# In the last batch's last slots, FFN sums and one p_lo chunk move to VectorE, and the FFN's product moves ahead of the last pair

## The edit

In slots 4 to 7 of the last batch VectorE sums the FFN's units, with one fused instruction for each (multiply by w2 and add to fg) instead of GpSimd's two. For the pairs of slots 5 to 7 of that batch VectorE makes the low part of chunk 2 as well as that of chunk 0, and GpSimd those of chunks 1, 3 and 4. In the output's last group the FFN's product is issued between pairs 6 and 7; in the last batch the group starts as soon as pair 6 has been read, and only pair 7's products wait for pair 7.

```diff
--- before.py
+++ after.py
@@ -54,6 +54,20 @@
 
 
     LOW_POOL, LOW_DVE = (1, 2, 3, 4), (0,)
+
+
+    LATE_SLOT = 4
+    LATE = PAIRS * (NB - 1) + LATE_SLOT + 1
+    LATE_POOL, LATE_DVE = (1, 3, 4), (0, 2)
+
+    def low_pool(g):
+        return LATE_POOL if g >= LATE else LOW_POOL
+
+    def low_dve(g):
+        return LATE_DVE if g >= LATE else LOW_DVE
+
+    def late(n, slot):
+        return n == NB - 1 and slot >= LATE_SLOT
 
 
     O_PAIRS = [range(0, 3), range(3, 6), range(6, PAIRS)]
@@ -282,9 +296,10 @@
 
 
         def low_there(g, c):
-            if c in LOW_POOL:
-                return p_lo_pool, len(LOW_POOL) * g + LOW_POOL.index(c) + 1
-            return p_lo_done, len(LOW_DVE) * g + LOW_DVE.index(c) + 1
+            done, more = min(g, LATE), max(g - LATE, 0)
+            if c in low_pool(g):
+                return p_lo_pool, len(LOW_POOL) * done + len(LATE_POOL) * more + low_pool(g).index(c) + 1
+            return p_lo_done, len(LOW_DVE) * done + len(LATE_DVE) * more + low_dve(g).index(c) + 1
 
 
         def stat_steps(tiles):
@@ -439,11 +454,11 @@
                 at = {(kind, which): k for row in table.values() for kind, which, k, _, _ in row}
                 for slot in range(PAIRS):
                     for c in range(CH):
-                        if c == 0 and CH - 1 in LOW_POOL:
+                        if c == 0 and CH - 1 in low_pool(PAIRS * n + slot):
                             p_low(PAIRS * n + slot, slot, CH - 1)
-                        if c - 1 in LOW_POOL and not (last and slot + 1 >= PAIRS):
+                        if c - 1 in low_pool(PAIRS * n + slot + 1) and not (last and slot + 1 >= PAIRS):
                             p_low(PAIRS * n + slot + 1, slot + 1, c - 1)
-                        for u in ffn_at(slot, c):
+                        for u in () if late(n, slot) else ffn_at(slot, c):
                             if u == 0 and not first:
                                 pool.wait_ge(job_done, at["O", -1] + 1)
                                 pool.sem_inc(pool_on, 1)
@@ -659,6 +674,12 @@
                 s = slice(c * 512, (c + 1) * 512)
                 dve.wait_ge(p_hi_done, CH * g + c + 1)
                 V.tensor_tensor(p_lo[:, p % 2, s], p32[:, p % 2, s], p_hi[:, p % 2, s], ALU.subtract).then_inc(p_lo_done, 1)
+
+            def ffn_late(n, u):
+                k = FFN_STEPS * n + 2 * u - 1
+                dve.wait_ge(relu_done, INNER * n + u + 1)
+                dve.wait_ge(ffn_step, k)
+                V.scalar_tensor_tensor(fg[:, :], fr[:, u % 2, :], w2s[:, u:u + 1], fg[:, :], ALU.mult, ALU.add).then_inc(ffn_step, 2)
 
             def y_norm(g, p, h):
                 src, b = y_bank[h][:, 0:TT * VW].rearrange("p (i d) -> p i d", d=VW), p % 2
@@ -704,7 +725,7 @@
                     if slot == 1 and not last:
                         normalise(n + 1)
                     for c in range(CH):
-                        if c == 0 and CH - 1 in LOW_DVE:
+                        if c == 0 and CH - 1 in low_dve(PAIRS * n + slot):
                             p_low(PAIRS * n + slot, slot, CH - 1)
                         if c == 0 and not (last and slot + 2 >= PAIRS):
                             max_rows(n, slot + 2)
@@ -714,7 +735,7 @@
                             y_norm(PAIRS * n + slot, slot, 0)
                         if not (last and slot + 3 >= PAIRS):
                             maxes(PAIRS * n + slot + 3, slot + 3, c)
-                        if c - 1 in LOW_DVE and not (last and slot + 1 >= PAIRS):
+                        if c - 1 in low_dve(PAIRS * n + slot + 1) and not (last and slot + 1 >= PAIRS):
                             p_low(PAIRS * n + slot + 1, slot + 1, c - 1)
                         for job in table[slot, c]:
                             before = None
@@ -723,6 +744,8 @@
                             if job[:2] == ("O", -1):
                                 before = o_before(job_base(n, False), False) + 1
                             read(n, *job, before=before)
+                        for u in ffn_at(slot, c) if late(n, slot) else ():
+                            ffn_late(n, u)
 
             def epilogue():
                 y_norm(PAIRS * NB - 1, PAIRS - 1, 1)
@@ -743,7 +766,7 @@
                 mm(o, lh, rl, False, False)
                 return mm(o, ll, rh, False, stop)
 
-            def job(n, first, kind, which, k, h, bank, x_read=None, y_read=None, o_read=None):
+            def job(n, first, kind, which, k, h, bank, x_read=None, y_first=None, y_read=None, o_read=None):
                 dst = job_bank[bank]
                 if positive(k - 1):
                     pe.wait_ge(job_read, k - 1)
@@ -773,16 +796,18 @@
                         last = nc.tensor.transpose(dst[:, i * P:(i + 1) * P], y32[:, which % 2, i, :], id32[:, :])
                 elif kind == "O":
                     pairs = O_PAIRS[which]
-                    pe.wait_ge(job_read, y_read)
+                    pe.wait_ge(job_read, y_read if y_first is None else y_first)
                     for p in pairs:
+                        if which < 0 and p == pairs[-1]:
+                            pe.wait_ge(ffn_step, FFN_STEPS * n)
+                            pe.wait_ge(w_hi_done, 7)
+                            for half in range(2):
+                                mm(dst[:, half * HALF:(half + 1) * HALF], wout[:, half, :], fg[:, :], False, False)
+                        if p == pairs[-1]:
+                            pe.wait_ge(job_read, y_read)
                         s = slice(p * C, (p + 1) * C)
                         last = three(dst[:, :], w_hi[:, 3, s], w_lo[:, 3, s], yT[:, p, 0, :], yT[:, p, 1, :],
-                                     p == pairs[0], which >= 0 and p == pairs[-1])
-                    if which < 0:
-                        pe.wait_ge(ffn_step, FFN_STEPS * n)
-                        pe.wait_ge(w_hi_done, 7)
-                        for half in range(2):
-                            last = mm(dst[:, half * HALF:(half + 1) * HALF], wout[:, half, :], fg[:, :], False, half == 1)
+                                     p == pairs[0], p == pairs[-1])
                 elif kind == "R":
                     pe.wait_ge(job_read, o_read)
                     for i in range(TT):
@@ -903,8 +928,10 @@
                         pv(n, first, PAIRS * n + slot, slot, c)
 
             def epilogue():
+                done = listing(False, True)
+                y_first = job_base(NB - 1, False) + done.index(("Y", PAIRS - 2)) + 1
                 for j in numbered_epilogue():
-                    job(NB - 1 if j[0] == "Y" else NB, False, *j, y_read=j[2], o_read=j[2])
+                    job(NB - 1 if j[0] == "Y" else NB, False, *j, y_first=y_first, y_read=j[2], o_read=j[2])
 
             batches(pe, prologue, body, epilogue)
```

## The program it belongs to

```python
xn = layernorm(x)                                   # x: 8 batches x 512 x 128
q, k, v = xn @ w_q, xn @ w_k, xn @ w_v              # 16 heads of 64
a = softmax(causal(q @ k.T / 8))
attn = (a @ v) @ w_o
s = xn @ Win + bin_                                 # 512 x 64
h = relu(s[..., None] * W1 + b1)                    # 16 units for each of the 64
ffn = (einsum('btmh,mh->btm', h, W2) + b2) @ Wout + bout
out = x + attn + ffn
```

## Where the time went without the edit

| | before |
|---|---|
| median of three runs | 640.36 us (639.57 to 641.77) |
| the profiled execution | 640.24 us |
| span in its trace | 638.5 us |
| busy: TensorE (PE) | 585.7 us, 92% |
| busy: VectorE (DVE) | 570.7 us, 89% |
| busy: ScalarE (ACT) | 538.3 us, 84% |
| busy: GpSimd (POOL) | 462.4 us, 72% |

### Its profile

The page is one execution under the profiler, slowest core; times in us unless marked ns, Lnnn a source line. Parts: engine busy times, 40 slices in busy tenths (PEclk is TensorE's granted clock), DMA queues, the critical chain, the costliest instruction groups (busy, mean ns, idle before and its releaser), DMA issues.

```text
span 638.5 us, 22051 instructions
## 1 busy us (share of the span) xinstructions
PE 585.7 (92%) x7696; PEld 430.0 (67%) x7696; DVE 570.7 (89%) x1821; ACT 538.3 (84%) x1043; POOL 462.4 (72%) x532
## 2 busy tenths in 40 slices
PE   0568999999999999999999999999999999999674
PEld 0125777777777777777777777777777777777452
DVE  7787999899999999899999999899999999999632
ACT  2328899889999899889999899889999899889861
POOL 9004698768977598768877598758877598758881
PEclk9869999999999999999999999999999999999997
DMA  9432333434344343444344343434334343444000
GB/s 267 103 91 55 85 83 91 100 89 98 85 100 102 76 102 93 101 94 103 76 99 101 85 101 85 101 91 101 85 94 102 75 115 81 102 101 101 20 1 17
DMA packets 67598, 58.32 MB, mean 91 GB/s; under 512 B 8608, under 2 KB 67104, under 8 KB 67488
## 3 DMA queue, kind: packets, MB, share of 16 engines
q1 hardware_dynamic: 67488, 56.91, 37.3%
HBM read 4.32 MB, written 2.10 MB: 10 GB/s over the span
## 4 chain that ended last, share of the span: by engine, by line
PE 56%; POOL 17%; issue 12%; ACT 7%; DVE 6%; POOLq 0%; DMA 0%; ACTq 0%; DVEq 0%
PE job L738 20%; PE score L738 15%; PE y L738 12%; POOL p_lo L415 7%; PE approx L738 6%; POOL fg L430 6%; POOL ft L427 4%; PE job L773 3%; ACT fr L509 2%; ACT p L493 2%; ACT p_hi L500 2%; DVE approx L645 1%; DVE stats L570 1%; DVE xn L598 1%; PE approx L813 1%
## 5 line engine op out<-in xcount | busy, mean ns | idle before, releaser
L415 POOL TENSOR_TENSOR p_lo<-p,p_hi 128x512 f16<-128x512 f32 x256 | 304.3, 1194 | 111.7 <-ACT p_hi L500 111.1
L645 DVE CUSTOM_DVE_ANT_0 approx<-approx,maskb 128x512 f32<-128x512 f32 (+3 forms) x512 | 241.6, 506 | 18.0 <-PE approx L738 17.7
L493 ACT ACTIVATE p<-score 128x512 f32<-128x512 f32 x320 | 197.7, 618 | 44.0 <-PE score L738 43.8
L500 ACT ACTIVATE p_hi<-p 128x512 f16<-128x512 f32 x320 | 209.1, 654 | 1.7
L738 PE MATMUL score<-stack 128*128 128x128 f16 (+6 forms) x1408 | 209.3, 264 | 0.6 <-ACT p L493 0.6
L738 PE MATMUL y<-v_hi,p_hi 128*128 128x65 f16 x1280 | 149.3, 194 | 12.2 <-POOL p_lo L415 9.4
L738 PE MATMUL y<-v_lo,p_hi 128*128 128x64 f16 x1280 | 149.6, 193 | 0.0
L738 PE MATMUL y<-v_hi,p_lo 128*128 128x65 f16 x1280 | 149.5, 193 | 0.0
L738 PEld LDWEIGHTS y<-v_hi,p_hi 128*128 128x128 f16 x1280 | 120.4, 97 | 33.4 <-POOL p_lo L415 16.1
L738 PE MATMUL approx<-stack 128*128 128x512 f16 (+3 forms) x512 | 122.9, 302 | 7.8 <-DVE mx L645 3.7
L738 PEld LDWEIGHTS y<-v_lo,p_hi 128*128 128x128 f16 x1280 | 118.5, 98 | 8.4
(11 more groups left out here) (84 smaller groups left out, 959.6 us busy)
## 6 DMA issues: line engine op xcount, KB each, us to landing
stack<-qk SPq DMA_DIRECT2D x384, 128.0 KB, 2.4
xs<-x_dram SPq DMA_DIRECT2D x8, 256.0 KB, 5.7
out_dram<-res SPq DMA_DIRECT2D x8, 256.0 KB, 2.6
stack<-mrow SPq DMA_DIRECT2D x64, 2.0 KB
w_raw<-wqT_dram SPq DMA_DIRECT2D x1, 512.0 KB, 3.9
w_raw<-wkT_dram SPq DMA_DIRECT2D x1, 512.0 KB, 5.7
w_raw<-wvT_dram SPq DMA_DIRECT2D x1, 512.0 KB, 6.6
w_raw<-wo_dram SPq DMA_DIRECT2D x1, 512.0 KB, 7.9
```

The source lines that it names most:

```text
L415: pool.tensor_tensor(p_lo[:, p % 2, s], p32[:, p % 2, s], p_hi[:, p % 2, s], ALU.subtract).then_inc(p_lo_pool, 1)
L493: nc.scalar.activation(p32[:, p % 2, c * 512:(c + 1) * 512], score_bank[(CH * p + c) % 2][:, :], ACT.Exp, scale=SCALE).then_inc(exp_done, 1)
L500: nc.scalar.activation(p_hi[:, p % 2, c * 512:(c + 1) * 512], p32[:, p % 2, c * 512:(c + 1) * 512], ACT.Copy).then_inc(p_hi_done, 1)
L645: last = V.tensor_tensor_reduce(src[:, at:at + w], src[:, at:at + w], maskb[:, T - w:T], 1.0, LOWEST, ALU.add, ALU.max, mx[:, b, h * TT + ...
```

## On the chip

New time over old: 0.9962, so close to no change.

The changed kernel takes 637.64 us (median of 18 runs, 637.0 to 640.78), the kernel before in the same comparison 640.66 us (18 runs, 638.1 to 642.39). The ratio is 0.9962, with a 95% interval of 0.9949 to 0.9974. The change makes the kernel faster, by 3.0 us by the medians; the forecast was about 5.

The account below looks back on a forecast made before the run. The last batch's late slots were taken as bound by a loop of waits through GpSimd, TensorE and ScalarE; 4.1 us there plus 0.7 in the tail made 4.8, a little more with the clock: 635.4 us, range 633.4 to 637.6.

Parts of the forecast that it names:

- the 3.25 forecast: Last batch, slots 4 to 7 up to the last yT: 4.1 us earlier, less 0.85 us for the tail's sums.
- its 1.57: Tail: pair 6 and the FFN's product fill TensorE's wait for the last yT, 1.57 us earlier.
- 4.1, less 0.85 for the sums in the tail: Last pair: product's third part starts 4.6 us earlier, output's second group takes back 0.5; two VectorE sums delay last normalisations 0.85.
- GpSimd's two sums per slot hold back chunk 4's low part: Last batch's late slots: chunk 4's low part stands behind both FFN sums; TensorE, then the next scores and ScalarE wait.
- Then ScalarE works without pause: Last batch's late slots: ScalarE's exponential of chunk 3 comes 1.25 us earlier in one slot, 2.5 us in the next.
- VectorE, half idle in these slots, should hold the rest: Last batch's late slots: VectorE has room for the rest of the moved work; no time was charged for it.
- The price of a sum: A VectorE FFN sum takes about 0.42 us, like its 256-element normalisation.
- The tail: After the slots: sums cost 0.85 us, the filled wait gives 1.57 us, together 0.7 us earlier; higher clock could add.
- The rival named: Sums waiting in VectorE's order delay normalisations and yT about 1.5 us in four slots: about 641.5 us; slower had chance 0.03.

## Review

### Why the prediction was half right

The direction was right, the size was not: 635.4 us (633.4 to 637.6) was forecast, 637.64 was measured, just outside the range. In a later comparison the same kernel took 636.77 us, inside it, so the last tenths are chance. That the time came so near has luck in it: the slots gave about 1 us of the 3.25 forecast, and the new order of the output gave more than its 1.57.

**The main cause.** The two FFN sums of a slot were put in VectorE's order ahead of normalisations of y, the first ahead of both and the second ahead of the later one, and TensorE waits for those. Taking GpSimd out of the loop should have brought the last four slots 3.25 us forward up to the last yT (4.1, less 0.85 for the sums in the tail). With the sums where the change puts them and no fall of the clock, as the profile with the output's order undone has it, that stretch went only from 27.83 to 26.77 us, a gain of 1.06. With nothing altered in the changed kernel but the sums moved behind the normalisations it took 24.16 us, a gain of 3.67 where 4.1 was forecast without the 0.85, and the kernel took 635.38 us against 636.77 for the changed kernel on the same chip (ratios to the kernel before 0.9906 and 0.9942). The sums take 2.93 us of the changed kernel's chain of waits, and none stands in the chain once they are moved behind. By the medians this move is worth 1.4 us, less than the 2.6 us between the two stretches; no profile has the changed kernel without the fall of the clock, so what makes up the rest stays open.

**"GpSimd's two sums per slot hold back chunk 4's low part": right.** With the sums given back to GpSimd and chunk 2 left on VectorE the slots were as long as before (27.83 us in both). Moving chunk 2 alone frees nothing, because GpSimd then merely waits longer for the FFN's unit, 1.98 us instead of 0.86. Moving the sums alone was not tried.

**"Then ScalarE works without pause": the step that failed.** A slot of 7.13 us was expected: 8.38 us between two exponentials of ScalarE, less its 1.25 us of waits. With the sums and chunk 2 on VectorE the three slots took 8.65, 7.86 and 6.17 us (the first 9.99 and 10.77 in the two profiles with the clock fallen). In slot 4, where VectorE also still takes the maxima of the last pair, chunk 2's low part (0.60 us) and the first sum (1.02) stand in front of them: TensorE waited 2.54 us instead of 0.91 for the maxima, and ScalarE then waited 1.50 us for scores. With the sums behind, TensorE's wait was 1.51 us and the slots took 7.63, 7.46 and 5.77 us; of ScalarE's waits for scores one of 0.49 and one of 0.44 us were left in these three slots. So part of the first slot's excess is chunk 2's, which the forecast put at nothing.

**"VectorE, half idle in these slots, should hold the rest": the assumption under it.** The busy share was right (VectorE was busy 11.5 of the 27.8 us before) and was the wrong thing to read. The instructions that TensorE waited for stood behind the moved ones: the normalisation behind the first sum of slot 4 began when that ended, at 603.08 us. So what a moved instruction costs is how long it and its own wait stand in front of the next one that somebody waits for. The Trainium skill, page "PSUM — Partial Sum Buffer", section "Engine vs sequencer instructions", calls the queues of ScalarE, VectorE and GpSimd strict FIFO. The trace agrees with it at that place.

**The price of a sum: mis-sized in one place.** 0.42 us was taken from a normalisation of the same width. Seven of the eight sums took 0.47 to 0.55 us, but the first took 1.10 us, from 601.98 to 603.08, while GpSimd made a low part from 601.64 to 602.79; it was 1.10 us beside such a low part in the two later profiles with the sums in this place too. The Trainium skill, page "SBUF — State Buffer", section "Who interferes with whom", says that a VectorE instruction with two SBUF inputs contends with a GpSimd one that reads SBUF, for a shared read interface, and that the order of issue decides which of the two is blocked. The trace agrees: the sum, the later of the two, ended 0.29 us after GpSimd's instruction. That this overlap alone makes the 1.10 us was read from the traces, not tried.

**The tail: right in kind.** The sums ahead of the last normalisations were to cost 0.85 us; putting them behind shortened that stretch from 4.09 to 3.30 us, 0.79. The new order of the output was to give 1.57 us, the wait for the last yT. From the end of the last turning of y to the start of VectorE's last addition into oT it was 6.02 us before (627.42 to 633.44), 4.31, 3.26, 3.89 and 4.04 us in four profiles with the new order, and 5.28 us with the old order and the sums on VectorE: 1.0 to 2.8 us, with the forecast inside. The spread goes with the clock: the four products of the FFN took 1.91 us before, at a granted 0.50, and 1.17 us with the old order and the sums on VectorE, at 0.88. Undoing the order alone took the changed kernel to 639.60 us, a ratio of 0.9989 (0.9976 to 1.0002) to the kernel before; with the order and chunk 2 kept and the sums on GpSimd it was 638.15 us, 0.996 (0.9946 to 0.9974). So most of the measured gain is the order's, 2.8 us by the medians, and of the share of the sums and chunk 2 about 1 us is left.

**The rival named: partly what happened.** "The sums hold up the normalisations and yT by about 1.5 us in each of four slots" was the mechanism, with too large a size. Against the kernel with the sums behind the normalisations, the four stretches from yT to yT were 1.02, 0.40, 0.40 and 0.79 us longer, 2.6 us together.

**What was not foreseen.** TensorE's granted clock can fall at its 2.54 us wait in slot 4: to 0.54 in the profile after, where the slot then took 9.99 us, against 8.65 us in the profile in which it stayed at 1.00. That is part of why the profiled changed kernel is only 0.8 us shorter in span than the one before, while the medians differ by 3.0 us.

### What to carry to other kernels

Before moving work to an engine with free time, read that engine's order at the very place: list who waits for its next instructions, and put the moved ones behind those if their own readers can wait. The sums here are needed only two units later and at the very end, so they could stand behind the normalisations, and that one move, with nothing else altered, took the changed kernel from 636.77 to 635.38 us. And time the parts of a change apart: here a reordering of ten matmuls brought most of a gain that the larger part was made for.

### What the runs showed of the hardware

Two profiles of the same changed kernel granted TensorE 0.54 and 0.50 in the stretch behind a wait of 2.54 us; with the output's last group in its old order the same wait was followed by 1.00, and with the sums behind the normalisations a wait of 1.51 us also by 1.00. The same wait thus did or did not cost the clock from one execution to another.

A VectorE sum of 128x256 took 0.48 us mostly and 1.10 us beside a low part on GpSimd; a pair of them took 1.10 us in one place and 2.31 us in another, where GpSimd's low parts ran at the same time. In the kernel with the sums behind the normalisations, the two sums of such a pair each ended 0.28 to 0.29 us after the low part beside it, as the 1.10 us one did; GpSimd's low parts kept their 1.16 us.
